# Perceiver on one core: a first cross attention with keys projected already transposed, row-tiled scores and outputs summed in PSUM, and a score ring of seven banks in the second

### Which function is being tuned?

```python
def _L0_xattn_ref(latents, context, cos, sin, ...):      # 16 heads of 64
    lat = layer_norm(latents, ln_lat_g, ln_lat_b)
    ctx = layer_norm(context, ln_ctx_g, ln_ctx_b)
    q = (lat @ Wq).reshape(b, n, HEADS, DHEAD).transpose(0, 2, 1, 3)
    k, v = jnp.split(ctx @ Wkv, 2, axis=-1)              # each to 16 heads of 64
    k = apply_rope(k, cos[None, None], sin[None, None])  # [x1*cos - x2*sin, x2*cos + x1*sin]
    attn = jnp.einsum('bhnd,bhsd->bhns', q, k) * scale
    attn = jnp.clip(attn, -11.0, 11.0)
    attn = jax.nn.softmax(attn, axis=-1)
    out = jnp.einsum('bhns,bhsd->bhnd', attn, v)
    return out.transpose(0, 2, 1, 3).reshape(b, n, INNER) @ Wo + bo

def _L1_xattn_ref(q, k, v, ...):                         # 16 heads of 32, plain softmax
    scores = jnp.einsum('bhqd,bhkd->bhqk', qh, kh) / jnp.sqrt(jnp.float32(Dk))
    weights = jax.nn.softmax(scores, axis=-1)
    x = jnp.einsum('bhqk,bhkd->bhqd', weights, vh)
```

### What was edited?

In `cross_attention_0` the weight columns of queries and keys are reordered on the host, so that the first and the second 32 dimensions of four heads each fill 128 partitions. The keys are projected with the weights as the stationary operand and 256 context rows as the moving one, and come out transposed. The rotation combines two such tiles, with cos and sin tables of 128 partitions by 2048, and no transpose of the keys is left. Scores are float32 matmuls of 32 rows, four heads side by side, two (first and second half) summed in PSUM. Outputs are float32 matmuls with the values stationary, 64 columns wide, two heads side by side, and sum in PSUM over all context rows of a batch. The sums of the exponentials are made by additions into SBUF on VectorE and one product with ones per batch. Statistics are taken per chunk of 256 rows, in the loop. Chunk loops are written out. In `attend_1` the ring has seven banks and the sums one, and the division comes ahead of the maximum.

```diff
-    CHUNKS = B * S // P
+    NT = 2
+    W = NT * P
+    CHUNKS = B * S // W
+    G, TG, HG = 2, 2, 4
+    UNITS = G * CHUNKS
+    PER = UNITS // B
-    BT, BK, BV, BKT, BS, BO = 0, 1, 3, 4, 5, 7
+    BO, BP, BS = 0, 2, 4
+    KEYS, TURN, VALS = (0, 1), 2, (3, 4)
+    USES = 5
...
             @block.gpsimd
+                for m in range(UNITS):
+                    pool.wait_ge(k_read, 4 * m + 4)
+                    if m >= 1:
+                        pool.wait_ge(s_ready, m)
+                    pool.tensor_tensor(kr[:, :, 0, :], kc[:, :, 0, :], ks[:, :, 1, :], ALU.subtract).then_inc(k_rot, 1)
+                    pool.tensor_tensor(kr[:, :, 1, :], kc[:, :, 1, :], ks[:, :, 0, :], ALU.add).then_inc(k_rot, 1)
...
             @block.scalar
+                for m in range(UNITS):
+                    n = m // 2
+                    if m >= 1:
+                        exps(m - 1)
+                    if m % 2 == 1 and n + 2 < CHUNKS:
+                        root_of(n + 2)
+                    if n + 1 < CHUNKS:
+                        context_out(n + 1, m % 2)
+                    for j in range(NT):
+                        values(m, j)
...
             @block.vector
+                def rotate(m, t):
+                    at = W * (m // 2 % (S // W))
+                    dve.wait_ge(k_ready, TG * m + t + 1)
+                    if m >= 1:
+                        dve.wait_ge(k_rot, 2 * m)
+                    kp = c.psum[:, bank(m, KEYS[t]), :].rearrange("p (e s) -> p e s", e=2)
+                    for to, table in ((kc, cos), (ks, sin)):
+                        dve.tensor_tensor(to[:, t], kp, table[:, at:at + W].unsqueeze(1).broadcast_to((P, 2, W)), ALU.mult)\
+                           .then_inc(k_read, 1)
+
+                def add(m):
+                    g = m % 2
+                    dve.wait_ge(p_clamped, HG * m + HG)
+                    for k in range(NT):
+                        if 2 * m + k >= 1:
+                            dve.wait_ge(added, 2 * m + k)
+                        dve.tensor_tensor(acc[:, g], acc[:, g], pr[:, :, :, k, :], ALU.add).then_inc(added, 1)
...
+                for m in range(UNITS):
+                    n = m // 2
+                    if m >= 1:
+                        clamp(m - 1)
+                    rotate(m, 0)
+                    rotate(m, 1)
+                    if m >= 1:
+                        add(m - 1)
+                    if m == PER:
+                        for g in range(G):
+                            divide(0, g)
+                        dve.memset(acc[:], 0.0).then_inc(consts, 1)
+                        dve.wait_ge(consts, 3)
+                    if n + 1 < CHUNKS:
+                        context_lo(n + 1, m % 2)
+                    if m % 2 == 0 and n + 2 < CHUNKS:
+                        spread(n + 2)
+                    if m % 2 == 1 and n + 2 < CHUNKS:
+                        norm(n + 2)
...
             @block.tensor
+                def project_k(m, t):
+                    n, g = divmod(m, 2)
+                    u = n % 2
...
+                    emptied(m, KEYS[t])
+                    for e in range(2):
+                        w = slice((2 * t + e) * P, (2 * t + e + 1) * P)
                         for k in range(KC):
+                            mm = three_passes(pe, c.psum[:, bank(m, KEYS[t]), W * e:W * e + W],
+                                              (wk_hi[:, g, k, w], wk_lo[:, g, k, w]),
+                                              (ct_hi[:, u, k, :], ct_lo[:, u, k, :]), k == 0, k == KC - 1)
+                    mm.then_inc(k_ready, 1)
...
+                def scores(m):
+                    g, b = m % 2, m // PER
+                    pe.wait_ge(k_rot, 2 * m + 2)
+                    if m >= 1:
+                        pe.wait_ge(p_ready, HG * m)
...
+                    for t in range(TG):
+                        for k in range(NT):
+                            at = W * t + P * k
+                            for e in range(2):
+                                for h in range(HG):
+                                    r = slice(32 * h, 32 * h + 32)
+                                    mm = pe.matmul(c.psum[:, BS + h, at:at + P], kr[r, t, e, P * k:P * k + P],
+                                                   q[r, TG * g + t, e, b * P:(b + 1) * P], start=e == 0, stop=e == 1)
+                    mm.then_inc(s_ready, 1)
+
+                def outputs(m):
+                    g, b = m % 2, m // PER
+                    first, last = m % PER < G, m % PER >= PER - G
+                    pe.wait_ge(p_clamped, HG * m + HG)
+                    pe.wait_ge(v_out, NT * m + NT)
...
+                    for t in range(TG):
                         for i in range(2):
+                            cols = slice((2 * t + i) * P, (2 * t + i + 1) * P)
+                            for k in range(NT):
+                                for x in range(2):
+                                    h = 2 * i + x
+                                    at = DH * (HG * t + h)
+                                    mm = pe.matmul(c.psum[DH * x:DH * x + DH, BO + g, cols], v[:, g, k, at:at + DH],
+                                                   pr[:, h, t, k, :], start=first and t == i == k == 0,
+                                                   stop=last and k == NT - 1, skip_group_check=True)
+                    mm.then_inc(av_done, 1)
...
+                for m in range(UNITS):
+                    n = m // 2
+                    for t in range(TG):
+                        project_k(m, t)
+                    if m >= 1:
+                        outputs(m - 1)
+                        if m == PER:
+                            sums(0)
+                    if n + 1 < CHUNKS:
+                        emptied(m, TURN)
+                        turn(n + 1, m % 2, bank(m, TURN))
+                    for j in range(NT):
+                        project_v(m, j)
+                    if m == 0:
+                        pe.wait_ge(ct_out, 4)
+                    scores(m)
+                outputs(UNITS - 1)
+                sums(1)
+
+        project_out(c, "x0", ot_hi, ot_lo, X0_WO, 2)
...
@@ attend_1 @@
-    RING, SUMS = 6, 6
+    RING, SUMS = 7, 7
...
+                    if n % U == 1 and g >= 1:
+                        divide(g - 1)
                     if n + LEAD < UNITS:
                         maximum(n + LEAD)
-                    if n % U == 1 and g >= 1:
-                        divide(g - 1)
...
-                    into = SUMS + g % 2
+                    into = SUMS
                     pe.wait_ge(p_ready, HG * n + HG)
-                    if u == 0 and half == 0 and g >= 2:
-                        pe.wait_ge(of_ready, g - 1)
+                    if u == 0 and half == 0 and g >= 1:
+                        pe.wait_ge(of_ready, g)
```

More of the change, by code:

```diff
@@ L33 @@
 E = 8
-GLANCE = 4
 X0_WQ, X0_WK, X0_WV, X0_WO = 0, 2, 4, 6
@@ L454, in cross_attention_0 @@
[L454 to L463, removed]
+        wk_hi = sb("wk_hi", [P, RESIDENT, KC, D], F32R)
@@ new lines, in cross_attention_0 @@
+        wk_lo = sb("wk_lo", [P, RESIDENT, KC, D], F32R)
+        q = sb("q", [P, G * TG, 2, T])
+        cos = sb("cos", [P, S])
+        sin = sb("sin", [P, S])
+        col = sb("col", [P, 2, KC])
+        raw = sb("raw", [P, 2, NT, D])
+        stats = sb("stats", [P, 2, NT, 6])
+        mv = sb("mv", [P, 2, NT, 2])
+        root = sb("root", [P, 2, NT])
+        rstd = sb("rstd", [P, 2, NT])
+        ct = sb("ct", [P, 2, W])
+        ct_hi = sb("ct_hi", [P, 2, KC, W], F32R)
+        ct_lo = sb("ct_lo", [P, 2, KC, W], F32R)
@@ new lines, in cross_attention_0 @@
+        kc = sb("kc", [P, TG, 2, W])
+        ks = sb("ks", [P, TG, 2, W])
+        kr = sb("kr", [P, TG, 2, W])
+        v = sb("v", [P, G, NT, D])
+        pr = sb("pr", [P, HG, TG, NT, P])
+        acc = sb("acc", [P, G, HG, TG, P])
+        ones = sb("ones", [P, DH])
+        inv = sb("inv", [P, 4, P])
+        bias = sb("bias", [P, D])
+        context_of = c.dram["ctx"].rearrange("b (n j p) d -> (b n) p j d", p=P, j=NT)
+        ctx_ready = [sem(f"ctx_ready{i}") for i in range(2)]
+        tables, bias_ready, consts = sem("tables"), sem("bias_ready"), sem("consts")
@@ L465, in _, with bank, load @@
+        ot_hi = ct_hi[:].rearrange("p u k t -> p (u k) t")
+        ot_lo = ct_lo[:].rearrange("p u k t -> p (u k) t")
+        def bank(m, i):
+            return BP + uses(m, i) % 2
+        with nc.Block(no_gpsimd_drain=True) as block:
             @block.sync
             def _(sp):
-                sp.dma_start(cos[:], c.dram["cos"].rearrange("(j p) d -> p j d", p=P)).then_inc(tables, 16)
-                sp.dma_start(sin[:, :, 0, :], c.dram["sin"].rearrange("(j p) d -> p j d", p=P)).then_inc(tables, 16)
+                def load(n):
+                    if n >= 2:
+                        sp.wait_ge(t_ready, 2 * (n - 1))
+                    sp.dma_start(raw[:, n % 2], context_of[n]).then_inc(ctx_ready[n % 2], 16)
```

(202 more changed lines are left out.)

396 lines of the change are left out of this document (62 added, 334 removed).

### Where does the old version spend its time?

The page is one execution under the profiler, slowest core; times in us unless marked ns, Lnnn a source line. Parts: engine busy times, 40 slices in busy tenths (PEclk is TensorE's granted clock), DMA queues, the critical chain, the costliest instruction groups (busy, mean ns, idle before and its releaser), DMA issues. The chain is left out here.

```text
span 2259.7 us, 36465 instructions
## 1 busy us (share of the span) xinstructions
PE 1977.6 (88%) x14452; PEld 1716.7 (76%) x14452; DVE 1254.5 (56%) x1771; ACT 896.1 (40%) x1329; POOL 194.5 (9%) x109
## 2 busy tenths in 40 slices
PE   2999999999995697899996987897879989888897
PEld 2788888888885575798985965795569988677775
DVE  7555555555544765687885124213437755577775
ACT  2323323232322633355453323432333444477764
POOL 1111111111101000122220000000020000000011
PEclk9999999999996798899997988997989999799999
DMA  8200000000003133354443200010024421367663
GB/s 288 94 14 14 14 14 14 14 14 14 9 1 121 69 121 109 133 184 169 168 180 122 74 19 2 21 37 1 3 79 169 168 94 58 131 261 285 255 246 154
DMA packets 46934, 222.42 MB, mean 98 GB/s; under 512 B 9824, under 2 KB 10080, under 8 KB 23408
## 3 DMA queue, kind: packets, MB, share of 16 engines
q1 hardware_dynamic: 45680, 212.57, 26.3%
q0 software_dynamic: 1152, 8.39, 0.9%
HBM read 220.42 MB, written 0.52 MB: 98 GB/s over the span
## 5 line engine op out<-in xcount | busy, mean ns | idle before, releaser
L152 DVE TENSOR_TENSOR w_lo<-raw,w_hi 128x2048 fp32r<-128x2048 f32 x132 | 301.3, 2291 | 134.8 <-ACT w_hi L144 128.2
L144 ACT CAST w_hi<-raw 128x2048 fp32r<-128x2048 f32 x130 | 246.6, 1907 | 237.4 <-PE psum L167 146.3
L165 PE MATMUL psum<-xt_hi,w_hi 128*128 128x256 f32 x976 | 284.8, 292 | 39.9 <-DVE w_lo L152 20.6
L166 PE MATMUL psum<-xt_lo,w_hi 128*128 128x256 f32 x976 | 280.3, 287 | 0.0
L167 PE MATMUL psum<-xt_hi,w_lo 128*128 128x256 f32 x976 | 280.0, 287 | 0.0
L165 PEld LDWEIGHTS psum<-xt_hi,w_hi 128*128 128x128 f32 x976 | 191.4, 196 | 47.7 <-issue 22.9
L166 PEld LDWEIGHTS psum<-xt_lo,w_hi 128*128 128x128 f32 x976 | 191.4, 196 | 0.3
L167 PEld LDWEIGHTS psum<-xt_hi,w_lo 128*128 128x128 f32 x976 | 191.1, 196 | 0.0
L721 DVE TENSOR_TENSOR x_acc<-x_acc,psum 128x325 f32<-128x325 f32 (+1 forms) x96 | 49.6, 516 | 249.1 <-PE psum L832 242.5
L1798 DVE TENSOR_REDUCE at_mx<-psum 128x1 f32<-128x512 f32 x128 | 79.5, 684 | 119.2 <-PE psum L1849 119.2
L832 PEld LDWEIGHTS psum<-x_v,x_pr 128*128 128x128 f32 x1024 | 129.0, 195 | 9.2 <-DVE x_acc L721 2.0
(11 more groups left out here) (340 smaller groups left out, 4696.1 us busy)
## 6 DMA issues: line engine op xcount, KB each, us to landing
raw<-in_weights SPq DMA_DIRECT2D x174, 1024.0 KB, 4.8
x_glance<-in_ctx SPq DMA_DIRECT2D x8, 1024.0 KB, 5.6
x_raw<-in_ctx SPq DMA_DIRECT2D x32, 256.0 KB, 2.6
x_raw<-in_ctx SPq DMA_DIRECT2D x16, 512.0 KB, 3.5
a_bv<-in_a_bv SPq DMA_DIRECT2D x1, 2048.0 KB, 7.2
residual<-in_x SPq DMA_DIRECT2D x1, 512.0 KB, 3.8
x_bias<-in_x_bo SPq DMA_DIRECT2D x2, 256.0 KB, 4.7
a_bias<-in_a_bo SPq DMA_DIRECT2D x2, 256.0 KB, 6.8
```

The costliest lines, as they stand in the source:

```text
L144: act.copy(to, self.raw[:, first % RAW]).then_inc(self.hi_ready, 1)
L152: dve.tensor_tensor(to, self.raw[:, first % RAW], hi.bitcast(F32), ALU.subtract)\
L165: pe.matmul(out, lhs[0], rhs[0], start=first, stop=False)
L166: pe.matmul(out, lhs[0], rhs[1], start=False, stop=False)
```

### How fast was the old version?

| stretch | what | length | PE busy | DVE busy | ACT busy | POOL busy | PEclk |
|---|---|---|---|---|---|---|---|
| 18 to 65 | queries, statistics, first key weights | 47.0 | 16.96 | 41.78 | 16.95 | 8.89 | 0.81 |
| 65 to 690 | the 32 chunks and their drain | 625.0 | 608.97 | 315.93 | 184.78 | 76.84 | 0.98 |
| 690 to 740 | transposed outputs, output projection, next block's start | 50.0 | 33.88 | 23.56 | 15.58 | 6.96 | 0.77 |
| 1340 to 1440 | `attend_1`, first batch | 100.0 | 78.10 | 44.88 | 36.22 | 0.00 | 0.86 |
| 1560 to 1656 | `attend_1`, second batch | 96.0 | 75.44 | 41.44 | 38.53 | 0.00 | 0.90 |

### What was predicted before the run?

TensorE was taken to bound the chunk loop. Savings of 94 us in the loop, 13 before it, 12 after it and 12 in `attend_1` make 131, less 6 for new stalls, giving 2134 us, range 2100 to 2175.

### Did it help?

New time over old: 0.9408, so faster.

The changed kernel took 2125.59 us (median of 4 runs, 2124.51 to 2126.67) against 2259.2 us (median of 4 runs); the ratio is 0.9408 with a 95% interval of 0.9391 to 0.9424. The profiled spans are 2125.0 and 2259.7 us, 134.7 us apart.

A forecast was written before the change was run, and what follows sets the result against it.

The forecast's parts named there:

- outputs: First cross attention's chunk loop: 32 output products in side-by-side pairs take 3.8 us per 256 context rows, against 6.8 before.
- scores: First cross attention's chunk loop: four times sixteen row-tiled score products take 4.1 us per 256 context rows, against 5.8 before.
- transposes: First cross attention's chunk loop: eight transposes take 0.8 us per 256 context rows, against 24 taking about 2.2 before.
- values: First cross attention's chunk loop: value projection keeps 48 products at 0.235 us, 11.3 us per 256 context rows.
- keys: First cross attention's chunk loop: key projection becomes 96 products of 256 columns at 0.12 us, 11.5 us per 256 rows.
- VectorE stays off the path: Chunk loop: rotation, clamp, sums and statistics take VectorE 9 to 11 us of a 15.8 us unit, so it should not bound.
- The loop and its ends: First cross attention's chunk loop: 5.9 us less per 256 context rows, 94 us over 16 such pairs of chunks.
- new stalls: Allowance of 6 us taken off the 131 us total gain, for waits the change might add.
- The end stage: After the chunk loop: output transposes and one chunk of drain go, saving some 12 us.
- The start: Before the chunk loop: statistics of all rows leave VectorE, so projection starts some 13 us earlier.
- The seventh bank: In `attend_1`: two waits per unit shorten by one exponential and one maximum; 12 us net in both batches.
- single sum bank: In `attend_1`: gives back some of the bank gain at each group; no separate size, included in the net 12 us.

### Why was the prediction right, and which of its terms were off?

The change made the kernel 134 us faster (2259.2 to 2125.6 us); forecast was 2134 us, between 2100 and 2175.

**The main cause: the chunk loop of the first cross attention is a sum of matmuls on TensorE, and that sum got smaller, mostly because small products now run side by side.** TensorE was busy 609 of 625 us in the loop before and 505 of 511 us after. The prediction took the time of 256 context rows as the sum of its products, each priced by the distance from one start to the next in the old trace, and got 37.3 us before and 31.5 after; the traces show 37.4 and 31.7. By group, before and after: outputs 6.7 and 3.8 us (forecast 3.8); scores 6.0 and 4.0 (4.1); transposes 2.3 and 0.8 (0.8); values 11.4 and 11.3 (11.3); keys 11.1 and 11.8 (11.5), now with 256 instead of 512 columns each. So 4.9 us of the gain are the scores and outputs, 1.5 us are the transposes of the keys, which are projected transposed already, and the narrower key products take 0.7 back.

That side by side is what makes the scores and outputs cheap is shown by two runs. With the same 32-row score products issued head by head, a product took about 0.2 us where four side by side take 0.25 together, and the kernel took 2357.4 us, slower than before the change; some 138 of the 232 us that this cost are the products, the rest a lower granted clock (0.85 over that loop, against 1.00). With the 64-column output products of one half issued after those of the other, 16 of them took 3.25 us instead of 1.90, and the kernel took 2166.2 us. The Trainium skill, TensorE: Matmul & The Clock Gate, section "Why this matters for your kernels", says that a single product of 32 rows takes the time of one of 128 rows and that the gain is the concurrency of the tiles. By that statement, the trace agrees: alone, the 32-row product took 0.197 us (an estimate at full clock) and one of 128 rows and 64 columns 0.203, and 32 of the 32-row products took some 6.3 us in turn and 1.99 in groups of four, a factor of 3.2.

**That VectorE stays off the path: right for the steady loop.** The estimate was 9 to 11 us of a unit of 15.8 (a unit is 256 context rows and half of the heads). The trace has 126.4 us in 190, or 10.5 per unit. With three more VectorE products in each unit, 2.0 us of work, TensorE was still busy 190.00 of 190.00 us. That kernel took 9.2 us more: about 2 in the loop, at its batch boundary and the end, and 6 in the last block at a lower granted clock (0.91 against 0.93), a part that stays unexplained.

**The loop and its ends: 5 us too good.** The prediction forecast 94 us for the loop and took off 6 for new stalls, net 88. The loop gave 82.7: its steady units gave 92.1, and its ends took 9.4. 32 steady units make 506.9 of its 516.3 us; the other 9.4 are the first unit, part of it at half clock, and the boundary between the batches. There the sums are multiplied with ones and divided before the next scores may start. TensorE's timeline of the changed kernel at that boundary, then VectorE's:

```profile
312.35 1.97 PE L833 MATMUL psum<-x_acc,x_ones 128*64 128x128 f32 x32 [2.82 <-DVE x_acc L654]
...
321.91 2.07 PE L802 MATMUL psum<-x_q,x_kr 32*128 32x128 f32 x64 [1.53 <-DVE normed L662]
```

```profile
313.49 3.36 DVE L660 RECIPROCAL x_inv<-psum 128x512 f32<-128x512 f32 x1 [1.20 <-PE psum L833]
316.89 0.69 DVE L662 TENSOR_TENSOR normed<-psum,x_inv 128x512 f32<-128x512 f32 x1
317.68 3.36 DVE L660 RECIPROCAL x_inv<-psum 128x512 f32<-128x512 f32 x1
321.07 0.69 DVE L662 TENSOR_TENSOR normed<-psum,x_inv 128x512 f32<-128x512 f32 x1
```

TensorE waits twice here, 2.82 us for the additions on VectorE and 1.53 for the second division. The two reciprocals are 3.36 us each. They return at the end of the loop, where nothing hides them: 571.5 to 579.8 us is the division of the second batch. The end stage still saved 12.9 us (forecast 12). The output transposes went, which with their copies took 690.1 to 695.7 us before; the rest, the shorter drain, was not taken apart.

**The start: forecast 13 us, 18.4 came.** With the statistics of all context rows off VectorE, the first key projection starts at 44.54 instead of 62.93 us. VectorE was busy 41.8 of 47 us there before and 18.4 of 32 after, so the mechanism fits; no run separates it. 1.0 us is an earlier end of the normalization in front (the next step starts at 17.27 instead of 18.28 us), and the other 17.4 come with the missing statistics and the other small VectorE work.

**The seventh bank: the mis-sized term.** A ring of PSUM banks is shared by the bounds and the scores of the second cross attention. Forecast were 12 us for its two batches, net of what the single sum bank gives back; the trace gives 23.0. With the attention loop there put back alone the kernel took 2146.4 us, 20.8 more; with the ring alone put back to six banks, 2146.0, or 20.5 more. So the direction and the wait that the prediction named were right (0.48 us for the maximum in front of the scores and 0.34 for the exponential in front of the bounds, in each unit inside a group, are gone), and the net price was half of what came. Four units with their boundary fell from 23.2 to 20.0 us. Of the 11.0 us of the first batch, 8.2 are its 11 units with bounds, 0.75 each, and 3.1 the five bounds taken ahead of them, which the prediction did not name. What it took off for the single sum bank it did not write down. The two runs with six banks, one with two sum banks and the later division and one with one and the earlier, differ by 0.35 us, far inside their spread. In the changed kernel TensorE does wait for the sum bank, 6.5 us in six places; what a second one would give beside seven banks no run shows.

The terms, forecast and measured: start 13 and 18.4; loop net of stalls 88 and 82.7; tail 12 and 12.9; second cross attention 12 and 23.0; the blocks between and behind, not forecast, -2.3. That is 125 and 134.7 us. The misses at the start and in the loop, 5.4 and 5.3 us, cancel, which is luck; the difference that is left is in the main the seventh bank's.

### What carries over to other kernels?

Where TensorE is busy all the time, price a rewrite by the distance from start to start of the products it will issue, taken from rows of the same shape, and write down which neighbours in the queue use different rows or columns of the array: the order of one loop nest was worth 232 us here, and that of another 41. Then look for what happens once per batch rather than once per unit (a reciprocal of a whole bank, a sum that the next scores wait for), because a steady unit without gaps hides it. A ring of banks is priced by the period of a unit, and each bank in it by the wait that ends last there.

### What was not expected of the hardware?

- The granted clock depends on what TensorE does, not only on whether it is busy. With the 32-row score products in turn, TensorE had no gap in nine of ten 50 us stretches, and yet their granted clock was 0.80 to 0.90, against 1.00 with the same products side by side. In three batches looked at, it fell from the 2.4 GHz to the 1.2 GHz level 6.1, 4.9 and 5.5 us after the first of the products that each use a quarter of the rows (in the batch that starts at 247.95 us, it was 1.00 from 252 to 253, 0.75 from 253 to 254 and 0.50 from 254 to 255), and rose again while full products ran. It cost some 95 us, an estimate, two fifths of that kernel's loss. The 64-column products in turn (3.3 us at a stretch) did not move it: 1.00.
- VectorE's reciprocal takes 3.36 us for 128x512 float32, five times the 0.69 us of a product with the same operand in PSUM.
- VectorE's additions of 128x1024 float32 in SBUF took 1.24 us each at the end of the loop, with GpSimd idle (2.48 us for two). Beside GpSimd's rotation the first of two still took 1.22 us and the second 2.20, and GpSimd's 128x512 subtraction, 1.28 us alone, took 2.21:

```profile
331.25 2.21 POOL L523 TENSOR_TENSOR x_kr<-x_kc,x_ks 128x512 f32<-128x512 f32 x1 [17.83 <-DVE x_ks L640]
332.34 2.20 DVE L654 TENSOR_TENSOR x_acc<-x_acc,x_pr 128x1024 f32<-128x1024 f32 x1
```

The first addition ran from 331.09 to 332.31 us, so each later operation is longer by about what the other engine still had to do: here the two engines took turns, and neither was slowed evenly.
